# Moving the value centring behind the row work, and forming the gate sums in column strips, in a fused cross-attention and mixture-of-experts kernel

## What was changed

The product for the gates is cut into four strips of 32 columns of TensorE, two for the query part and two for the context part, and ScalarE and VectorE add the two parts. The head means move from the first stage into the stretch after the split of the rows and into attention rounds 0 to 4; the centring on GpSimd moves with them. The norms of `mu` are powers of -0.5 on GpSimd, spread over partitions by TensorE, in place of a square root on ScalarE and a reciprocal on VectorE. Each of the three row pieces is sent by its own wait. Four PSUM banks, not two, take the transposes; the gate biases come in two DMAs, not eight, and a product spreads them; `mu` is loaded last of the inputs and `W1` after the attention (its buffer holds decay matrices before); two filler products `warm` go.

```diff
+        W1 = sb("W1", [P, DC, E, HID])
         DEC = [D0[:].rearrange("p (c h i) -> p c h i", c=NC, h=H),
-               CX[1][:].rearrange("p b d -> p (b d)").rearrange("p (c h i) -> p c h i", c=NC, h=H)]
-        SIN = [v.rearrange("p c h i -> p (c h i)").rearrange("p (e b s) -> p e b s", e=E, b=NB) for v in DEC]
+               W1[:].rearrange("p k e j -> p (k e j)").rearrange("p (c h i) -> p c h i", c=NC, h=H)]
+        SIN = [v.rearrange("p (e b s) -> p e b s", e=E, b=NB)
+               for v in (D0[:], CX[1][:].rearrange("p b d -> p (b d)"))]
...
+        QKB = [0, 1, 5, 3]
+        GTB = [2, 7]
         ROWT = [(5, 0), (0, DC * P)]
...
+            load(2)
+            for g, v in ((0, Wi_b), (1, Wf_b)):
+                sp.dma_start(BW[H * g:H * g + H, 0:1], v.unsqueeze(1)).then_inc(bias_in, 16)
+            for b in range(3, NB):
+                load(b)
             sp.dma_start(MU[:], mu.rearrange("(k p) e s -> p k (e s)", p=P)).then_inc(mu_in, 16)
-            for b in range(2, NB):
-                load(b)
-
-            for g, v in ((0, Wi_b), (1, Wf_b)):
-                for b in range(GB):
-                    sp.dma_start(BG[g * GH + H * b:g * GH + H * b + H, 0:1], v.unsqueeze(1)).then_inc(bias_in, 16)
...
             for b in range(NB):
-                if b % GB == 0:
-                    sp.wait_ge(split, 2 * NS * (b // GB + 1))
                 hb = slice(H * (b % GB), H * (b % GB) + H)
                 if b >= 2:
                     sp.wait_ge(arg_ps, 4 * (b - 1))
                 for a in range(NS):
+                    if b % GB == 0:
+                        sp.wait_ge(split, 2 * NS * (b // GB) + 2 * a + 1)
                     sp.dma_start(MROW[a:a + 1, b % 2], MHL[hb, b // GB, a, :]).then_inc(rows_in[b % 2], 16)
+                if b == 1 or b == GB:
+                    sp.wait_ge(split, 2 * NS * (b // GB + 1))
                 for k in range(2 if b else 0):
...
+            sp.wait_ge(hd_ps, NT)
+            for k in range(DC):
+                sp.dma_start(W1[:, k], w1[:, k * P:(k + 1) * P, :].rearrange("e p h -> p e h")).then_inc(moe_in, 16)
...
-                    centre(b - 1)
-            centre(NB - 1)
+                if b == 1:
+                    late_mask()
+            pool.wait_ge(mu_in, 16)
+            pool.tensor_tensor(MUQ, MU[:], MU[:], ALU.mult).then_inc(musq, 1)
+            head_mask()
+            pool.wait_ge(mu_max, 1)
+            pool.tensor_tensor(MUR[:], MUR[:], neghalf[:, 0:EC], ALU.pow).then_inc(mu_rs, 1)
             recon_matrix()
+            centre(0)
...
             ev(0)
+            centre(1)
             ev(1)
 
             pool.wait_ge(q_sb, NT)
             pool.wait_ge(vec_in, 16 * NVEC)
             recon_weight()
             for b in range(NB):
+                if b == 0:
+                    centre(2)
                 pool.wait_ge(s_ps, NC * b + NC)
                 residual(b)
...
+                if b < 5:
+                    centre(b + 3)
...
+            def gate_sum(g):
+
+                act.wait_ge(gate_ps, GB * (g + 1))
+                if g == 1:
+                    act.wait_ge(row_step, 8)
+                act.copy(GA, PS[2 * GH:4 * GH, GTB[g], 0:SEQ]).then_inc(ga_sb, 1)
...
-            decay(0, 0)
             act.wait_ge(rows_one, 1)
             act.wait_ge(split, 2 * NS)
             for k in range(2):
                 act.dma_start(GROW[NS:KR, 0, k, :], GHL[HPC * k:HPC * k + HPC, 0]).then_inc(rows_in[0], 16)
+            gate_sum(1)
+            decay(0, 0)
             decay(0, 1)
...
             def gates(b):
 
                 pe.wait_ge(qk_sb, NC * (b + 1))
-                if b == GB:
-                    pe.wait_ge(mu_max, 1)
+                if b == 0:
+                    pe.wait_ge(wt_step, 3)
                 g, w = b // GB, GH - H - H * (b % GB)
-                for k in range(4):
-                    mm = pe.matmul(PS[0:2 * GH, 2 + g, 0:SEQ], WZ[:, k, w:w + 2 * GH],
-                                   QKT[:, NC * b:NC * b + NC, k, :], start=(b % GB == 0 and k == 0),
-                                   stop=(b % GB == GB - 1 and k == 3))
+                for k in range(2):
+                    for j in range(4):
+                        kk, i = 2 * (j // 2) + k, GH * (j % 2)
+                        mm = pe.matmul(PS[GH * j:GH * j + GH, GTB[g], 0:SEQ], WZ[:, kk, w + i:w + i + GH],
+                                       QKT[:, NC * b:NC * b + NC, kk, :], start=(b % GB == 0 and k == 0),
+                                       stop=(b % GB == GB - 1 and k == 1))
                 mm.then_inc(gate_ps, 1)
+
+            def gate_biases():
+                pe.wait_ge(bias_in, 16 * 2)
+                pe.wait_ge(sel_sb, 1)
+                pe.matmul(PS[0:2 * GH, 6, EC:EC + 1], SEL[:].rearrange("p g b h -> p (g b h)"), BW[:],
+                          start=True, stop=True).then_inc(bg_ps, 1)
+
+            def mu_norms():
+                pe.wait_ge(bg_sb, 1)
+                pe.wait_ge(musq, 1)
+                for e in range(EC):
+                    for k in range(DC):
+                        mm = pe.matmul(PS[:, 6, e:e + 1], MUQ[:, k, e * P:(e + 1) * P], ones[:, 0:1],
+                                       start=(k == 0), stop=(k == DC - 1))
+                mm.then_inc(mu_sum, 1)
+
+            def mu_factors():
+                pe.wait_ge(mu_rs, 1)
+                for e in range(EC):
+                    mm = pe.matmul(PS[:, 5, ES + e * P:ES + (e + 1) * P], MUR[:, e:e + 1].to_broadcast([P, P]), ident[:],
+                                   start=True, stop=True)
+                mm.then_inc(mu_bc, 1)
...
+            for t in range(4):
+                qk_transposes(t)
+            gates(0)
+            qk_transposes(4)
+            qk_transposes(5)
+            gates(1)
+            gate_biases()
+            qk_transposes(6)
+            qk_transposes(7)
+            gates(2)
+            qk_transposes(8)
+            gates(3)
+            for t in range(9, 12):
+                qk_transposes(t)
+            gates(4)
+            qk_transposes(12)
+            qk_transposes(13)
+            gates(5)
+            mu_norms()
+            qk_transposes(14)
+            qk_transposes(15)
+            gates(6)
...
             def pv(b, c):
                 pe.wait_ge(c_sb, NC * b + c + 1)
+                pe.wait_ge(ve_sb, NC * b + c + 1)
...
             args_direct(0)
+            gates(NB - 1)
             rows_transposes(0)
+            mu_factors()
             args_direct(1)
             scores(0)
...
-                if v < 2:
-                    pe.wait_ge(dec_sb, 4)
-                    warm(1, 5)
...
                 for c in range(NC):
-                    dve.tensor_scalar(VL[:, NC * b + c], CX[c][:, b].rearrange("p (h v) -> p h v", h=H)[:, :, HD - 1],
-                                      HD ** 0.5, None, ALU.mult).then_inc(v_last, 1)
-                dve.wait_ge(v_sum, NC * (b + 1))
-                dve.wait_ge(v_last, NC * (b + 1))
-                vm, vl = VM[:, NC * b:NC * b + NC], VL[:, NC * b:NC * b + NC]
-                dve.tensor_tensor(vm, vm, vl, ALU.subtract).then_inc(v_dif, 1)
-                dve.wait_ge(v_dif, b + 1)
+                    dve.scalar_tensor_tensor(out=VM[:, NC * b + c],
+                                             in0=CX[c][:, b].rearrange("p (h v) -> p h v", h=H)[:, :, HD - 1],
+                                             scalar=-HD ** 0.5, in1=VM[:, NC * b + c], op0=ALU.mult,
+                                             op1=ALU.add).then_inc(v_dif, 1)
+                dve.wait_ge(v_dif, NC * (b + 1))
                 dve.tensor_scalar(vm, vm, 1.0 / (HD - HD ** 0.5), None, ALU.mult).then_inc(v_mean, 1)
...
+                dve.wait_ge(ga_sb, g + 1)
                 if g == 0:
-                    dve.wait_ge(bias_in, 16 * 2 * GB)
-                dve.tensor_scalar(GT[:], PS[0:2 * GH, 2 + g, 0:SEQ], BG[:, 0:1], None, ALU.add).then_inc(st, 1)
+                    dve.wait_ge(bg_sb, 1)
+                dve.scalar_tensor_tensor(out=GT[:], in0=PS[0:2 * GH, GTB[g], 0:SEQ], scalar=BG[:, 0:1], in1=GA,
+                                         op0=ALU.add, op1=ALU.add).then_inc(st, 1)
...
+            def floor_mu():
+
+                dve.wait_ge(mu_sum, 1)
+                dve.tensor_scalar(MUR[:], PS[:, 6, 0:EC], NORM_FLOOR_SQ, None, ALU.max).then_inc(mu_max, 1)
 
             def unit_mu():
 
-                dve.wait_ge(mu_step, 1)
+                dve.wait_ge(mu_bc, 1)
                 dve.wait_ge(vec_in, 16 * NVEC)
                 for k in range(DC):
-                    dve.scalar_tensor_tensor(out=MU[:, k], in0=MU[:, k], scalar=SCL[:, 0:1], in1=MUN[:], op0=ALU.mult,
+                    dve.scalar_tensor_tensor(out=MU[:, k], in0=MU[:, k], scalar=SCL[:, 0:1], in1=PS[:, 5, ES:2 * ES], op0=ALU.mult,
                                              op1=ALU.mult).then_inc(mu_step, 1)
...
             stats(0)
+            norm(0)
             stats(1)
```

(123 more changed lines are left out.)

## The program it belongs to

```python
gate_in = jnp.concatenate([q, k, v], axis=-1)          # k = v = ctx
itilde = jnp.einsum('bsd,hd->bhs', gate_in, Wi_w) + Wi_b[None, :, None]
ftilde = jnp.einsum('bsd,hd->bhs', gate_in, Wf_w) + Wf_b[None, :, None]
csum = jnp.cumsum(jax.nn.log_sigmoid(ftilde), axis=-1)
Dtilde = where(tril, csum[i] - csum[j], -inf) + itilde[j]
D = jnp.exp(Dtilde - max_d)
Ctilde = jnp.einsum('bhid,bhjd->bhij', qh, kh) * D / TAU
maxit = jnp.maximum(jnp.abs(jnp.sum(Ctilde, axis=-1, keepdims=True)), jnp.exp(-max_d))
Htilde = jnp.einsum('bhij,bhjd->bhid', Ctilde, vh) / (maxit + 1e-06)
# x + per-head norm of Htilde * gn_w + gn_b, then:
mu_unit = _l2norm(mu, axis=0)
logits = jnp.einsum('bnd,des->bnes', x_unit * scale, mu_unit)
# dispatch softmax over tokens, combine softmax over slots, experts w1, w2 with gelu
```

## The kernel as it stood

| | before |
|---|---|
| median of 3 runs | 192.97 us (192.72 to 193.19) |
| profiled execution | 192.93 us, span 191.1 us |
| TensorE busy | 166.6 us (87%) |
| VectorE busy | 139.4 us (73%) |
| ScalarE busy | 101.5 us (53%) |
| GpSimd busy | 91.9 us (48%) |
| DMA | 9.96 MB |

### Its profile

How to read it: one execution, slowest core, us unless ns; L and a number is a source line. 1 busy time by engine, 2 the same in 40 slices (tenths; PEclk the granted TensorE clock), 3 DMA queues, 4 the chain that set the end, 5 groups by cost and what they waited for, 6 DMA issues and landing times.

```text
span 191.1 us, 4129 instructions
## 1 busy us (share of the span) xinstructions
PE 166.6 (87%) x1479; PEld 125.1 (65%) x1479; DVE 139.4 (73%) x363; ACT 101.5 (53%) x243; POOL 91.9 (48%) x131
## 2 busy tenths in 40 slices
PE   0549999998889999999999987789899988699992
PEld 0535665675648677686777875679689857476681
DVE  5499999988568778999999896994835830365643
ACT  8524439713865653656755758886858834500000
POOL 5276697963022367688978893760513150000000
PEclk9999999999999999999999999999999999999999
DMA  4897399100001100000000000000000000003324
GB/s 127 258 363 229 72 227 196 30 3 8 8 3 21 34 20 5 4 4 7 1 3 0 3 2 2 0 0 3 0 0 0 2 0 3 0 3 110 110 75 149
DMA packets 14198, 9.96 MB, mean 52 GB/s; under 512 B 5577, under 2 KB 14161, under 8 KB 14177
## 3 DMA queue, kind: packets, MB, share of 16 engines
q1 hardware_dynamic: 14144, 9.68, 18.8%
q10 hardware_dynamic: 32, 0.01, 0.0%
HBM read 7.39 MB, written 2.10 MB: 50 GB/s over the span
## 4 chain that ended last, share of the span: by engine, by line
PE 51%; DVE 25%; ACT 6%; issue 5%; SPq 5%; DMA 3%; POOL 3%; ACTq 0%; DVEq 0%; POOLq 0%
PE PS L1027 8%; PE PS L932 6%; PE PS L799 4%; PE PS L761 4%; PE PS L860 4%; PE PS L1015 4%; PE PS L886 4%; DVE Q L1082 3%; PE PS L843 3%; PE PS L763 3%; DVE VM L1059 3%; DMA X<-in_x 2%; DVE ST L1074 2%; SPq L326 2%; PE PS L998 2%
## 5 line engine op out<-in xcount | busy, mean ns | idle before, releaser
L460 POOL TENSOR_TENSOR SM<-SM,neghalf 128x16 f32<-128x16 f32 x8 | 23.5, 2938 | 5.0 <-DVE SM L1228 5.0
L417 POOL TENSOR_TENSOR X<-X,GNB 128x512 f32<-128x512 f32 x8 | 10.2, 1277 | 21.2 <-PE PS L799 21.1
L723 PE MATMUL PS<-QKT,WZ 128*64 128x256 f32 x64 | 16.2, 400 | 0.0
L568 ACT ACTIVATE D<-PS 128x512 f32<-128x512 f32 x16 | 9.4, 596 | 12.2 <-PE PS L763 7.9
L886 PE MATMUL PS<-MU,QKT 128*128 128x256 f32 x64 | 15.3, 381 | 0.7 <-ACT QKT L612 0.6
L523 ACT COPY QKT<-PS 128x512 f32<-128x512 f32 x16 | 8.8, 588 | 12.3 <-PE PS L713 12.2
L1027 PE MATMUL PS<-QKT,VE 128*128 128x256 f32 x64 | 14.6, 384 | 0.0
L495 POOL TENSOR_SCALAR QKT<-QKT,DR 128x256 f32<-128x256 f32 x16 | 7.5, 478 | 14.2 <-DVE DR L1286 14.1
L761 PE MATMUL PS<-late,identb 128*128 128x512 bf16 x30 | 11.4, 381 | 2.9 <-ACT C L568 1.6
L1027 PEld LDWEIGHTS PS<-QKT,VE 128*128 128x128 f32 x64 | 11.9, 190 | 2.7 <-DVE QKT L1369 1.2
L568 ACT ACTIVATE C<-PS 128x512 f32<-128x512 f32 x16 | 9.6, 598 | 7.7 <-PE PS L763 7.3
(11 more groups left out here) (183 smaller groups left out, 452.4 us busy)
## 6 DMA issues: line engine op xcount, KB each, us to landing
X<-in_x SPq DMA_DIRECT2D x8, 256.0 KB, 4.5
C<-in_ctx SPq DMA_DIRECT2D x16, 128.0 KB, 4.2
W<-in_L_ffn_w SPq DMA_DIRECT2D x4, 512.0 KB, 8.5
out<-QKT SPq DMA_DIRECT2D x7, 256.0 KB, 2.1
MROW<-MHL SPq DMA_DIRECT2D x24, 4.0 KB
MU<-in_L_ffn_mu SPq DMA_DIRECT2D x1, 256.0 KB, 4.3
B2R<-in_L_ffn_b SPq DMA_DIRECT2D x16, 16.0 KB, 1.7
out<-QKT SPq DMA_DIRECT2D x2, 128.0 KB, 2.0
```

Source lines behind the costliest of these rows:

```text
L417: pool.tensor_tensor(xb, xb, GNB[:].unsqueeze(1).to_broadcast([P, NC, D]), ALU.add).then_inc(xb_sb, 1)
L460: pool.tensor_tensor(SM[:, u, 4], SM[:, u, 3], neghalf[:], ALU.pow).then_inc(gn_rs, 1)
L568: act.activation(DEC[b % 2][:, c, half:H:2, :], PS[:, arg_bank(v, half), :].rearrange("p (h i) -> p h i", h=HPC), ACT.Exp).then_inc(dec_sb, 1)
L723: mm = pe.matmul(PS[0:2 * GH, 2 + g, 0:SEQ], WZ[:, k, w:w + 2 * GH], QKT[:, NC * b:NC * b + NC, k, :], start=(b % GB == 0 and k == 0), sto ...
```

## Timing with the edit

Faster: a run takes 2.5% less time than it did.

The changed kernel takes 188.04 us (median of 4 runs, 187.59 to 188.46), against 192.89 us for the kernel before in the same comparison: a ratio of 0.9747, with a 95% interval of 0.9717 to 0.9777. The span of the profiled execution falls from 191.1 to 186.7 us.

What follows compares the result with a forecast made beforehand. VectorE was taken to bound the kernel up to the first attention rounds, then x's arrival and TensorE's transposes and gates. Sum: 193.0 - 6.5 (earlier v=2) + 1.5 (late head means) = 188.0 us, between 184.5 and 191.5.

Steps and rivals of the forecast that it cites:

- The direction: Whole kernel: faster than the 193.0 us before, with chance 0.87; 0.04 the same, 0.09 slower.
- the early mechanism: Before the first attention rounds: head means, about 1.4 us per batch, leave VectorE; x and TensorE's transposes and gates then limit.
- The strips: Gates on TensorE: strips run beside one another, 1.0 to 1.3 us per batch where it was 1.94.
- The single sends: Row sends behind the split: sending pieces singly hides about 2 us of the 4.20 us of sends.
- The entry: Up to step v=2: split ends near 33 us, 7 us earlier; v=2 starts near 41 us, 6.5 us gained.
- the split's: End of the last row split: near 33 us where it was 40.1 us, 7 us earlier.
- the arrival of `x` and TensorE: First stage without head means: arrival of x and TensorE's transposes and gates become the limit; split ends near 33 us.
- GpSimd's matrix and centring: Before v=2: matrix (3.8 us before) after the mu norms' floor, then batch 0's centring (1.3 us), precede the needed keys.
- The rounds: Rounds 0 to 4: six head means cost VectorE 8 us, mostly absorbed; rounds 3 and 4 lose about 1.5 us in all.
- The slower side: Gates: strips of 256 columns don't overlap, calls take 3.9 us, TensorE holds back rows; about 198 us; chance slower 0.09.
- The experts' stage: Experts' stage after the attention rounds: stays as it is, no term in the sum.

## Afterwards

### Why the prediction came out right, and where its steps missed

The time was forecast at 188.0 us and measured at 188.04. The direction and the early mechanism hold, but two terms of the sum were too small, one a gain and one a loss, and their errors cancelled. That the time fits to 0.1 us is luck.

- **The main cause** is that the head means left VectorE's first stage, with TensorE light enough to follow. VectorE had bound that stage (busy 9.5 of 10 us). With the head means put back, the squares of `mu` ahead of most of the centring, and all else of the change kept, the kernel took 192.66 us, 0.5% under the kernel before; with the head means moved it took 188.04 us. The strips are the condition for it: with the old 64-column gates in the changed kernel, ten executions took 192.1 to 195.5 us, in ratio to the kernel before 0.9998 (0.9942 to 1.0055). Neither is worth much without the other, since in one case VectorE and in the other TensorE holds back the rows. The smaller parts of the change (single sends, load order, four banks, norms of `mu`, biases) stood in every one of these kernels and were not tested apart.
- **The strips.** Forecast: 1.0 to 1.3 us per gate call for 1.94. Measured: 1.07 us, and 1.93 us for the first call alone. Right.
- **The single sends.** Forecast: about 2 us of the 4.20 us of sends hidden. Measured: the sends end 2.36 us after the last split, where it was 4.3 us. Right in size; but the load behind them no longer releases the third step (v=2), as no DMA shows ahead of it.
- **The entry, the first term that missed.** Forecast: the last split of the rows ends near 33 us, 7 us earlier, and the third step starts near 41 us, 6.5 us earlier. Measured: 30.31 us, 9.8 us earlier, and 37.94 us, 9.15 us earlier (10.0 us by the scores of that step). The term that was too small is the split's. The eight head means had held VectorE for 10.1 us ahead of the split, and 9.8 us were gained. The forecast let the arrival of `x` and TensorE take some 4 us back; but from 8 to 30 us VectorE waited only 1.1 us for `x` and 1.4 us for the gates, whose fourth call was through at 19.25 us. Behind the split some 2.6 us were lost again, about as much as forecast, but not where: GpSimd's matrix and centring were to hold back the first keys. They were done by 32.74 us; the keys waited for VectorE's copy of the token columns at 32.95 us, behind two head means (30.24 to 33.04 us). The forecast had given these two no price there.
- **The rounds, the second.** Forecast: the late head means cost 1.5 us in all, in rounds 3 and 4. Measured: the lead over the kernel before, by the start of the same step's scores, falls by 5.8 us, from 10.0 at the third step to 4.2 at the thirteenth (v=12). Leaving out the head means of batches 5 to 7 gave back 2.1 us of span, leaving out GpSimd's addition of `GNB` to `X` in rounds 2 to 6 gave back 2.5 us, and both together 4.6 us, to 183.69 us; the lead then fell by only 0.4 us to the last step. The forecast counted only VectorE's own work. It missed that a VectorE that is later against TensorE does its additions just when GpSimd does its own: in one round the sum that makes `Q`, 0.69 us before, took 1.78 us where GpSimd's 1.27 us addition had started 0.04 us before it. The Trainium skill, "SBUF — State Buffer", section "SBUF: two separate sides", says that a VectorE instruction with two inputs in SBUF and a GpSimd instruction that reads SBUF exclude each other for the whole instruction, and that whichever starts first goes first. This trace agrees: the sum ended 0.55 us after GpSimd's had ended, and with that addition left out it took 0.69 us again.
- **The slower side.** The forecast that serial strips would make some 198 us didn't come about; each gate call took 1.07 us but the first.
- **The experts' stage** was forecast to stay as it is. From the last step's scores to the end it is 88.2 us before and 88.0 us after. Right; the later load of `W1` shows nowhere.
- **The clock** was no part of the sum. It fell to 0.83 from 80 to 90 us, after TensorE had waited 2.0 us for VectorE. Fillers in the waits held it at 1.00 and the kernel took 189.01 us, so this fall isn't what the time hangs on.

How much of the 5.8 us is VectorE's occupation by head means and how much is collision can be told only for the stretch as a whole: at the last step the two runs with one of them left out gained 3.2 and 3.5 us, the run with both 5.2 us, so their effects overlap. Nor is it shown apart that VectorE's lateness sets the collisions off. With the head means and centring back in the first stage VectorE's instructions in these six steps were some 0.5 us longer, taken together, than the shortest of their kind, against 3.5 us in the changed kernel, and the sum took 0.69 us in every round; with only the late head means left out it was still over 4 us.

### What to carry to other kernels

Work taken off a full engine pays at once only if the next engine in line has room too; here the move of the head means and the strips were each worth 0.5% or nothing without the other, and the whole change 2.5%. Work that is moved into a stage where its engine is already busy 9 of 10 us can cost more than its own time: three head means of some 1.3 us each stood in the rounds where the lead fell by 5.4 us. Count its own time, and then look at what its delay makes it meet, above all where VectorE and GpSimd both read two operands from SBUF. And where a prediction ends at the right time, follow the lead step by step through the trace; two errors of 3.5 and 4.3 us lay behind this one.

### What the runs showed of the hardware

- Whether VectorE and GpSimd collide depends on what stands beside what. GpSimd's 1.28 us addition ran beside VectorE's decay product, which reads PSUM, and that took its usual 1.22 us; beside the sum of two SBUF operands it made 1.78 us of 0.69. From the scores of v=6 to those of v=12 VectorE's instructions were, taken together, about 0.5 us longer than the shortest of their kind in the kernel before and 3.5 us in the one after. Leaving out 3 centrings on GpSimd won nothing, leaving out 5 additions gave 2.5 us of span.
- Lighter work on TensorE went with a lower clock. With strips but VectorE as the bound, it was busy 5.4 of 10 us from 20 to 30 us, and the granted clock of the next 10 us was 0.66 and 0.71 in two kernels; the kernel before was busy 10.00 of 10 us there and had 1.00.
- Sixteen gate records in four strips of 32 columns take 1.07 us, where eight of 64 columns take 1.94 us: twice the records in 55% of the time.
